# A mixture of experts that takes its experts by falling number of tokens

## The chip, the cores and the metric

The kernel runs on one core of one Trainium2 chip. The metric is the time of one execution on the device in microseconds (us); smaller is better.

## What is computed

`x` has 4 x 256 tokens of 256 numbers. First an attention-like step with a quantised product, then a mixture of experts with shared experts:

```python
x = x + xattn(layernorm(x), ctx)            # 8-bit quantised product with ctx, per batch
xf = layernorm(x)                           # 1024 tokens of 256
scores = sigmoid(xf @ gate_w.T)             # 64 experts
choice = scores + e_bias
# the 4 best of 8 groups of experts (by the sum of their two best), then the 8 best experts in them
w = scores[chosen] / sum(scores[chosen]) * 2.5
y = sum over the chosen experts e of  w[e] * ((silu(xf @ Wg[e].T) * (xf @ Wu[e].T)) @ Wd[e].T)
x = x + y + shared_expert(xf)
```

Each token goes to 8 of 64 experts, so there are 8192 pairs of token and expert. The bias of the experts is spread widely (standard deviation 0.793), so that some experts get nearly all tokens and many get none.

## The kernel before

A first part (attention, gate, choice of experts) runs over 8 chunks of 128 tokens. Then the pairs are sorted by expert. Each expert's pairs stand in a row, and each expert takes as many slots of 128 rows as it needs; an expert without tokens takes none. `counts` (lines 1020 to 1032) and `cumulate` (lines 1034 to 1041) count tokens and slots on PE with two triangular matrices: `before_f`, with a one where an expert comes before another, and `trie_bf`, with a one where it comes before it or is the same. POOL makes both at the start (lines 431, 432, 442, 443), by number of the expert. DVE makes from the sums each pair's row (`sidx`, line 838), the output's row (`yidx`, line 886) and tables of the slots' experts (lines 861 to 876). `slot_ge` and `used_ge` (lines 850, 851) hold for every slot which experts lie wholly ahead of it; their number, summed over experts by PE (line 1046), is the number of the slot's expert. `regs_ok` (line 881) tells the other engines that the tables are there.

The 8 pairs of a token have ranks 0 to 7 in the order of their rows. POOL scatters the normalised tokens into `xs`, rank by rank, 8 chunks to a rank (line 477). A slot's rows are loaded by ACT from `xs` five slots ahead (`load_rows`, line 553); ACT first waits until the highest rank that these rows hold is stored (line 555). Behind the wait stand all later instructions of ACT.

The loop runs over quads of four slots (lines 591, 917, 1110). For each slot PE turns the rows, multiplies with the gate and up weights in three terms of high and low parts (line 1095), turns the product and multiplies with the down weights (line 1134). ACT makes the high parts of the next weights (line 304), DVE the low parts (line 308), and DVE multiplies the result with the pair's weight (line 930). ACT stores four slots at a time into `ys` (line 588), at the start of the next quad.

SP loads the weights, one expert after another, into a ring of four (lines 387 to 407). For each expert it reads two values from tables (`used_expert`, line 361, and `first_slot`, line 364), waits until the low parts of the expert four places earlier are made, issues the gate and up weights (line 262), waits for and announces the load before it (line 367), waits for the outputs of the expert whose place the down weights take, issues these (line 265), and announces the down weights before them. All this is one stream in a fixed order.

POOL gathers the results (line 493), again rank by rank, 8 gathers to a rank. Before each rank it waits until the last quad that holds an output of this rank is stored (line 489). After the loop DVE adds the gathered planes up (lines 937 to 944), the last rank in four parts, and SP stores `out`.

Of the kernel before, what the change touches and what calls it, by code (L numbers as in the profile page):

```python
# [5 lines left out]
def xattn_moe_kernel(  # L6
# [14 lines left out]
    ALU = mybir.AluOpType  # L21
# [3 lines left out]
    P = 128  # L25
# [37 lines left out]
    with ctx:  # L63
        def sb(name, shape, dt=fp32):
            return ctx.enter_context(nc.sbuf_tensor(name, shape, dt))

        def sem(name):
            return ctx.enter_context(nc.semaphore(name))
# [90 lines left out]
        yidx = sb("yidx", [P, C, 8], i32)  # L159
        slot_ge = sb("slot_ge", [E, COLS])  # L160
        used_ge = sb("used_ge", [E, E + 1])
        window = sb("window", [TOPK, COLS])
        window_ge = sb("window_ge", [TOPK, COLS])

# [47 lines left out]
            sem(n) for n in ("mask_ok", "cnt_ps", "cnt_ok", "pre_ps", "off_ps", "ntl_ok", "cum_ps"))  # L212
        pos_ok, place_ok, home_ok, low_ok, need_ok, need_ps = (
            sem(n) for n in ("pos_ok", "place_ok", "home_ok", "low_ok", "need_ok", "need_ps"))
        ge_ok, slot_ps, regs_ok = (sem(n) for n in ("ge_ok", "slot_ps", "regs_ok"))
        cw_ok = sem("cw_ok")
        sh_gu, sh_act, sh_up, sh_int, sh_int_v, sh_out, sh_fin = (
# [27 lines left out]
        ATT_AFTER = {c: max(d for d in range(c) if ATT_BUFFER[d] == ATT_BUFFER[c])  # L245
                     for c in range(C) if ATT_BUFFER[c] in ATT_BUFFER[:c]}

        MADE = 18

        def loop_over_quads(eng, quads, quad):  # L250

# [20 lines left out]
        assert 2 * COLS + 2 * (E + 1) <= 512  # L272
        LOW, DELTA = H, H + P
        CNT, OFF, CUM, TOTAL = 0, P, P + E, P + E + 2
        WINDOW, NEED, TURN, TOP_ROW = 0, COLS, 2 * COLS, 2 * COLS + P

        UNITS = 2 * NS
# [137 lines left out]
        def _(pool):  # L415
# [12 lines left out]
            step(pool.memset(ident[:, :], 0.0))  # L428
            step(pool.memset(ident_bf[:, :], 0.0))
            step(pool.memset(tri_bf[:, :], 1.0))  # L430
            step(pool.memset(trie_bf[:, :], 1.0))
            step(pool.memset(before_f[:, :], 1.0))
            step(pool.memset(tie[:, :, :], 1.0))
            step(pool.memset(ones_bf[:, :], 1.0))
            step(pool.memset(ones_f[:, :], 1.0))
# [3 lines left out]
            cut(ident[:, :], [[-1, P]], 1, ALU.not_equal, 1.0)  # L439
            cut(ident_bf[:, :], [[-1, P]], 1, ALU.not_equal, 1.0)  # L440
            cut(tri_bf[:, :], [[1, P]], -1, ALU.is_gt, 0.0)
            cut(trie_bf[:, :], [[1, E]], -1, ALU.is_ge, 0.0)
            cut(before_f[:, :], [[1, E]], -1, ALU.is_gt, 0.0)
            cut(tie[:, :, :], [[1, NGROUP], [-1, NGROUP]], 0, ALU.is_gt, 0.0)
            step(pool.iota(iota_row[:, :], pattern=[[1, COLS]], base=0, channel_multiplier=0,
                           allow_small_or_imprecise_dtypes=True))
            step(pool.iota(window_end[:, :], pattern=[[P, COLS]], base=P, channel_multiplier=0,
                           allow_small_or_imprecise_dtypes=True))
            assert steps[0] == MADE

# [170 lines left out]
        def _(v):  # L621
# [185 lines left out]

            step(v.tensor_tensor(cw, scores[:, :, :], mask_bf[:, :, :], ALU.mult))
            settle()
            step(v.tensor_reduce(wsum[:, :], cw, X, ALU.add))  # L810
            settle()
            step(v.tensor_scalar(wsum[:, :], wsum[:, :], 1e-20, None, ALU.add))
            v.wait_ge(cnt_ps, 1)
            v.tensor_copy(cnt[:, :], bank[1][0:E, CNT:CNT + P]).then_inc(cnt_ok, 1)
            settle()
            step(v.reciprocal(winv[:, :], wsum[:, :]))
            v.wait_ge(cnt_ok, 1)
            step(v.tensor_scalar(ntl[:, :], cnt[:, :], 1.0 / P, (P - 1.0) / P - HALF, ALU.mult, ALU.add))
            settle()
            step(v.tensor_scalar(winv[:, :], winv[:, :], SCALE, None, ALU.mult))  # L820
            step(v.tensor_scalar(ntl[:, :], ntl[:, :], ROUND, ROUND, ALU.add, ALU.subtract))
            settle()
            v.tensor_tensor(cw, cw, winv[:, :].unsqueeze(2).to_broadcast([P, C, E]), ALU.mult).then_inc(cw_ok, 1)
            step(v.tensor_scalar(has[:, :], ntl[:, 0:1], 1.0, None, ALU.min))

            v.wait_ge(pre_ps, 1)
            v.wait_ge(off_ps, 1)
# [7 lines left out]
            for c in range(C):  # L835
# [9 lines left out]
            shared_mult(v, UNITS - 2)  # L845
            v.wait_ge(cum_ps, 1)
            step(v.tensor_copy(cum_col[:, :], bank[1][0:E, CUM:CUM + 2]))
            step(v.tensor_scalar(quads_f[:, 0:1], bank[1][0:1, TOTAL:TOTAL + 1], 1.0 / R, (R - 1.0) / R - 0.375, ALU.mult, ALU.add))
            settle()
            v.tensor_scalar(slot_ge[:, :], iota_row[0:E, :], cum_col[:, 0:1], None, ALU.is_ge).then_inc(ge_ok, 1)  # L850
            v.tensor_scalar(used_ge[:, :], iota_row[0:E, 0:E + 1], cum_col[:, 1:2], None, ALU.is_ge).then_inc(ge_ok, 1)
            step(v.tensor_tensor(pos[:, :, :], pos[:, :, :],
                                 bank[7][:, DELTA:DELTA + E].unsqueeze(1).to_broadcast([P, C, E]), ALU.add))
            step(v.tensor_reduce(low_col[:, :], bank[7][0:TOPK, LOW:LOW + P], X, ALU.min))
# [92 lines left out]
        def _(pe):  # L947
# [72 lines left out]
            def counts():  # L1020

                pe.wait_ge(mask_ok, 2)
                for c in range(C):
                    ins = pe.matmul(bank[1][0:E, CNT:CNT + P], mask_bf[:, c, :], ones_bf[:, :], start=(c == 0), stop=(c == C - 1))
                ins.then_inc(cnt_ps, 1)
                for c in range(C):
                    for d in range(c + 1):
                        ins = pe.matmul(bank[0][:, c * E:(c + 1) * E], (tri_bf if d == c else ones_bf)[:, :], mask_bf[:, d, :],
                                        start=(d == 0), stop=(d == c))
                ins.then_inc(pre_ps, 1)  # L1030
                pe.wait_ge(cnt_ok, 1)
                pe.matmul(bank[1][:, OFF:OFF + E], cnt[:, :], before_f[:, :], start=True, stop=True).then_inc(off_ps, 1)

            def cumulate():

                pe.wait_ge(ntl_ok, 3)
                pe.matmul(bank[1][0:E, CUM:CUM + 2], trie_bf[:, :], nh_bf[:, :], start=True, stop=True)
                pe.matmul(bank[1][0:1, TOTAL:TOTAL + 1], nh_bf[:, 0:1], ones_bf[0:E, 0:1], start=True, stop=True)
                pe.matmul(bank[7][:, DELTA:DELTA + E], excess[:, :], before_f[:, :], start=True, stop=True)
                pe.wait_ge(low_ok, 1)  # L1040
                pe.transpose(bank[7][0:TOPK, LOW:LOW + P], rank_low[:, :], ident[:, :]).then_inc(cum_ps, 1)

            def slot_experts():
                pe.wait_ge(ge_ok, 2)
                pe.matmul(bank[0][0:TOPK, WINDOW:WINDOW + COLS], excess[:, 0:TOPK], slot_ge[:, :], start=True, stop=True)
                rows_of = ((ones_f[0:E, 0:1], slot_ge), (has[:, 0:1], slot_ge), (ones_f[0:E, 0:1], used_ge), (ntl[:, 0:1], used_ge))
                for (a, n), (weight, beyond) in zip(SLOT_ROWS, rows_of):
                    ins = pe.matmul(bank[1][0:1, a:a + n], weight, beyond[:, :], start=True, stop=True)
                ins.then_inc(slot_ps, 1)
# [136 lines left out]
```

## Time and profile before

| | us |
|---|---|
| median of 3 runs | 372.2 |
| lowest and highest run | 370.0, 373.3 |
| span of the profiled execution | 370.1 |
| PE busy in the span | 267.1 |
| DVE busy in the span | 267.0 |
| ACT busy in the span | 168.5 |
| POOL busy in the span | 165.6 |

The span runs from the first to the last instruction of the profiled execution; what lies around it isn't shown for this execution alone. PE is TensorE, PEld its loading of weights, DVE VectorE, ACT ScalarE, POOL GpSimd, SP SyncE. A busy share is a mean over parts of the kernel that have different limits: the first 100 us are the attention and the choice of experts, then comes the loop over slots, and the last 35 us hold no matmul.

### The profile page before, as it was taken

The numbers are of one execution on the slowest core, as the hardware profiler recorded it, in microseconds if no ns is written. First come the engines' busy times: TensorE is split into PE (matmuls) and PEld (weight loads), VectorE is DVE, ScalarE is ACT, GpSimd is POOL, SyncE is SP. The second block draws the span as 40 slices with busy tenths as digits, with TensorE's granted clock in tenths as the row PEclk, the third lists the DMA queues.
The fourth block names the chain that finished last, engine by engine and source line by source line (L and its number), as shares of the span: only waits on it lengthen the run. The fifth ranks groups of instructions, "written<-read, shape, count | busy, mean of one in ns | idle before, by whom it ended". The sixth has DMA issues, their size and how long they took to land.

```text
span 370.1 us, 7966 instructions
## 1 busy us (share of the span) xinstructions
PE 267.1 (72%) x1431; PEld 217.3 (59%) x1432; DVE 267.0 (72%) x640; ACT 168.5 (46%) x407; POOL 165.6 (45%) x164
## 2 busy tenths in 40 slices
PE   0101479979959499999999996898999989990000
PEld 0001165444748388888888885687888878880000
DVE  4799779996436268888887885565788887888832
ACT  1071542310126156667766764455676666660000
POOL 5015410427777778770000000445302773788882
PEclk9999999998979889999999999798999999997555
DMA  7999960004967479799757796898948899774134
GB/s 236 409 425 428 425 265 3 0 0 141 339 236 252 159 257 333 252 299 283 228 177 245 213 273 192 263 280 257 298 128 269 265 309 294 217 224 136 57 118 137
DMA packets 49241, 86.23 MB, mean 233 GB/s; under 512 B 5676, under 2 KB 38220, under 8 KB 47180
## 3 DMA queue, kind: packets, MB, share of 16 engines
q1 hardware_dynamic: 18652, 41.10, 32.0%
q10 hardware_dynamic: 24432, 26.12, 22.3%
q0 software_dynamic: 6144, 18.88, 15.3%
q14 instruction: 10, 0.08, 0.1%
q8 instruction: 3, 0.05, 0.1%
HBM read 46.07 MB, written 40.01 MB: 233 GB/s over the span
## 4 chain that ended last, share of the span: by engine, by line
PE 35%; DMA 13%; issue 12%; POOL 11%; DVE 10%; SPq 4%; POOLq 1%; ACT 1%; ACTq 1%; DVEq 1%
PE bank L1095 14%; PE bank L1134 13%; POOL xs L477 7%; PE bank L1120 4%; PE bank L1089 3%; DMA d_ring<-w_down 3%; DMA rows<-xs 3%; DMA early_c<-w_gu 3%; POOL xw L493 2%; POOL s_int L493 2%; SPq L361 1%; DMA xs<-xw,sidx 1%; SPq L364 1%; DVE gtop L778 1%; DMA ys<-y 1%
## 5 line engine op out<-in xcount | busy, mean ns | idle before, releaser
L1134 PE MATMUL bank<-d_ring,early_c 88*128 x336 | 93.8, 404 | 6.4 <-ACT early_c L594 5.3
L308 DVE TENSOR_TENSOR gu_lo<-early_c,gu_hi 128x704 fp32r<-128x704 f32 x87 | 76.9, 884 | 1.0 <-ACT gu_hi L304 0.6
L477 POOL DMA_INDIRECT xs<-xw,sidx x64 | 66.1, 1033 | 24.1 <-issue 23.2
L493 POOL DMA_INDIRECT early<-ys,yidx x24 | 26.2, 1094 | 102.4 <-DMA ys<-y 96.0
L1134 PEld LDWEIGHTS bank<-d_ring,early_c 88*128 88x128 f32 x336 | 60.5, 198 | 19.0 <-issue 12.6
L304 ACT ACTIVATE gu_hi<-early_c 128x704 fp32r x87 | 68.0, 782 | 5.9 <-issue 5.8
L930 DVE TENSOR_SCALAR y<-bank,rows 128x256 f32<-128x256 f32 x84 | 40.6, 483 | 34.2 <-PE bank L1134 32.7
L1095 PE MATMUL bank<-gu_hi,r_hi 128*128 128x352 f32 x170 | 63.8, 375 | 0.7 <-DVE r_lo L314 0.7
L1095 PE MATMUL bank<-gu_hi,r_lo 128*128 128x352 f32 x170 | 56.2, 331 | 0.0
L1095 PE MATMUL bank<-gu_lo,r_hi 128*128 128x352 f32 x170 | 56.1, 330 | 0.0
L594 ACT ACTIVATE early_c<-bank 88x256 f32<-88x256 f32 x84 | 31.9, 380 | 49.9 <-PE bank L1120 34.0
L604 ACT ACTIVATE early_t<-bank 128x176 f32<-128x176 f32 x84 | 26.6, 317 | 39.2 <-PE bank L1095 26.6
L314 DVE TENSOR_TENSOR r_lo<-bank,r_hi 128x256 fp32r<-128x256 f32 x86 | 36.0, 419 | 10.6 <-ACT r_hi L286 9.5
L321 DVE TENSOR_TENSOR early_t<-early_t,bank 128x176 f32<-128x176 f32 x85 | 28.5, 336 | 19.4 <-ACT early_t L604 15.2
L1089 PE MATMUL bank<-ident,rows 128*128 128x128 f32 x172 | 34.4, 282 | 6.3 <-DMA rows<-xs 5.8
L1120 PE MATMUL bank<-ident,early_t 128*88 128x128 f32 x168 | 33.8, 284 | 6.7 <-DVE early_t L321 6.4
L1089 PEld LDWEIGHTS bank<-ident,rows 128*128 128x128 f32 x172 | 24.4, 147 | 17.9 <-DMA rows<-xs 6.5
L286 ACT ACTIVATE r_hi<-bank 128x256 fp32r<-128x256 f32 x86 | 32.0, 372 | 4.4 <-PE bank L1089 4.4
L1095 PEld LDWEIGHTS bank<-gu_hi,r_hi 128*128 128x128 f32 x170 | 33.3, 196 | 1.1 <-issue 0.9
L1095 PEld LDWEIGHTS bank<-gu_lo,r_hi 128*128 128x128 f32 x170 | 33.5, 197 | 0.0
L1095 PEld LDWEIGHTS bank<-gu_hi,r_lo 128*128 128x128 f32 x170 | 33.0, 194 | 0.0
L1004 PE MATMUL bank<-xfT,sgu_sb 128*128 128x512 f32 (+1 forms) x48 | 24.9, 673 | 0.5 <-ACT scores L547 0.5
(199 smaller groups left out, 291.3 us busy)
## 6 DMA issues: line engine op xcount, KB each, us to landing
ys<-late SPq DMA_DIRECT2D x16, 1024.0 KB, 23.4
rows<-xs ACTq DMA_DIRECT2D x89, 160.0 KB, 3.3
early_c<-w_gu SPq DMA_DIRECT2D x37, 352.0 KB, 3.9
ys<-y ACTq DMA_DIRECT2D x22, 512.0 KB, 4.2
d_ring<-w_down SPq DMA_DIRECT2D x36, 176.0 KB
xc<-x SPq DMA_DIRECT2D x2, 512.0 KB, 4.0
xc<-ctx_kn SPq DMA_DIRECT2D x1, 1024.0 KB, 9.3
xs<-xw,sidx POOLq DMA_INDIRECT x64
```

The source lines that it names most:

```text
L286: act.activation(r_hi[:, b, :, :], XT[b][:, 0:H].rearrange("p (k t) -> p k t", k=KB), ACT.Copy).then_inc(rhi_ok, 1)
L304: act.activation(gu_hi[:, b:b + 1, :], gu_ring[:, bass.ds(nth % R, 1), :], ACT.Copy).then_inc(ghi_ok, 1)
L308: v.tensor_tensor(gu_lo[:, b:b + 1, :], gu_ring[:, bass.ds(nth % R, 1), :], gu_hi[:, b:b + 1, :].bitcast(fp32), ALU.subtract).then_inc(glo ...
L314: v.tensor_tensor(r_lo[:, b, :, :], XT[b][:, 0:H].rearrange("p (k t) -> p k t", k=KB), r_hi[:, b, :, :].bitcast(fp32), ALU.subtract).then_ ...
L477: pool.indirect_dma_start(out=xs, out_offset=bass.IndirectOffsetOnAxis(ap=sidx[:, c, at:at + 1], axis=0), in_=xw[:, c, :], in_offset=None, ...
L493: pool.indirect_dma_start(out=back[k][:, c, :], out_offset=None, in_=ys, in_offset=bass.IndirectOffsetOnAxis(ap=yidx[:, c, at:at + 1], axi ...
L594: act.activation(iT[:, r % 2, :, :], IT[r % 2][0:I0, 0:2 * P].rearrange("p (s t) -> p s t", s=2), ACT.Copy).then_inc(iT_ok, 1)
L930: v.tensor_scalar(y[:, odd, r, :], OB[r % 2][:, 0:H], rows[:, place, bass.ds(expert + H, 1)], None, ALU.mult).then_inc(y_ok, 1)
L1089: ins = pe.transpose(XT[b][:, k * P:(k + 1) * P], rows[:, r, k * P:(k + 1) * P], ident[:, :])
L1095: ins = pe.matmul(GB[b][:, 0:GU], r[:, b, k, :], gu[:, b, k * GU:(k + 1) * GU], start=(s == 0), stop=(s == len(parts) - 1))
L1120: ins = pe.transpose(IT[b][0:I0, s * P:(s + 1) * P], inter[:, b, s * I0:(s + 1) * I0], ident[:, :])
L1134: ins = pe.matmul(OB[b][:, 0:H], iT[:, b, s, :], d_ring[:, place, s, :], start=(s == 0), stop=(s == 1))
```

## The change

The experts are taken by falling number of tokens. The two triangular matrices aren't made at the start but by DVE from the counts. Each expert's size is its count times 64 plus 63 minus its number, so that equal counts fall by number. The counts are needed along rows as well, by eight more matmuls. As the number of experts ahead of a slot is no longer the number of the slot's expert, DVE makes `slot_in` and `used_in`, with a one only for the expert that the slot belongs to (0 for slots past the end), and PE sums `num_col`, the experts' numbers, with them. DVE's order around the counts changes too. The core of the diff:

```diff
@@ pool: constants
-            step(pool.memset(trie_bf[:, :], 1.0))
-            step(pool.memset(before_f[:, :], 1.0))
-            cut(trie_bf[:, :], [[1, E]], -1, ALU.is_ge, 0.0)
-            cut(before_f[:, :], [[1, E]], -1, ALU.is_gt, 0.0)
+            step(pool.iota(rev_row[:, :], pattern=[[-1, E]], base=E - 1, channel_multiplier=0,
+            step(pool.iota(rev_col[:, :], pattern=[[0, 1]], base=E - 1, channel_multiplier=-1,
+            step(pool.iota(num_col[:, :], pattern=[[0, 1]], base=0, channel_multiplier=1,
@@ vector: counts
             step(v.tensor_tensor(cw, scores[:, :, :], mask_bf[:, :, :], ALU.mult))
             settle()
+            v.wait_ge(cnt_ps, 1)
+            step(v.scalar_tensor_tensor(size_row[:, :], OB[0][0:E, CROW:CROW + E], float(E), rev_row[:, :], ALU.mult, ALU.add))
+            step(v.tensor_scalar(size_col[:, :], bank[1][0:E, CNT:CNT + 1], float(E), rev_col[:, 0:1], ALU.mult, ALU.add))
+            settle()
+            v.tensor_scalar(before_f[:, :], size_row[:, :], size_col[:, 0:1], None, ALU.is_lt).then_inc(turn_ok, 1)
+            v.tensor_copy(cnt[:, :], bank[1][0:E, CNT:CNT + P]).then_inc(cnt_ok, 1)
+            v.tensor_scalar(trie_bf[:, :], size_row[:, :], size_col[:, 0:1], None, ALU.is_le).then_inc(turn_ok, 1)
             step(v.tensor_reduce(wsum[:, :], cw, X, ALU.add))
             settle()
             step(v.tensor_scalar(wsum[:, :], wsum[:, :], 1e-20, None, ALU.add))
-            v.wait_ge(cnt_ps, 1)
-            v.tensor_copy(cnt[:, :], bank[1][0:E, CNT:CNT + P]).then_inc(cnt_ok, 1)
-            settle()
-            step(v.reciprocal(winv[:, :], wsum[:, :]))
             v.wait_ge(cnt_ok, 1)
             step(v.tensor_scalar(ntl[:, :], cnt[:, :], 1.0 / P, (P - 1.0) / P - HALF, ALU.mult, ALU.add))
             settle()
+            step(v.reciprocal(winv[:, :], wsum[:, :]))
+            step(v.tensor_scalar(ntl[:, :], ntl[:, :], ROUND, ROUND, ALU.add, ALU.subtract))
+            settle()
             step(v.tensor_scalar(winv[:, :], winv[:, :], SCALE, None, ALU.mult))
-            step(v.tensor_scalar(ntl[:, :], ntl[:, :], ROUND, ROUND, ALU.add, ALU.subtract))
+            step(v.tensor_scalar(has[:, :], ntl[:, 0:1], 1.0, None, ALU.min))
             settle()
             v.tensor_tensor(cw, cw, winv[:, :].unsqueeze(2).to_broadcast([P, C, E]), ALU.mult).then_inc(cw_ok, 1)
-            step(v.tensor_scalar(has[:, :], ntl[:, 0:1], 1.0, None, ALU.min))
@@ vector: slots
             step(v.tensor_copy(cum_col[:, :], bank[1][0:E, CUM:CUM + 2]))
+            step(v.tensor_tensor(begin_col[:, :], bank[1][0:E, CUM:CUM + 2], nh_bf[:, :], ALU.subtract))
...
             v.tensor_scalar(used_ge[:, :], iota_row[0:E, 0:E + 1], cum_col[:, 1:2], None, ALU.is_ge).then_inc(ge_ok, 1)
+            v.wait_ge(ge_ok, 2)
+            v.scalar_tensor_tensor(slot_in[:, :], iota_row[0:E, :], begin_col[:, 0:1], slot_ge[:, :], ALU.is_ge, ALU.subtract).then_inc(ge_ok, 1)
+            v.scalar_tensor_tensor(used_in[:, :], iota_row[0:E, 0:E + 1], begin_col[:, 1:2], used_ge[:, :], ALU.is_ge, ALU.subtract).then_inc(ge_ok, 1)
@@ tensor: counts, cumulate, slot_experts
                 for c in range(C):
-                    ins = pe.matmul(bank[1][0:E, CNT:CNT + P], mask_bf[:, c, :], ones_bf[:, :], start=(c == 0), stop=(c == C - 1))
+                    pe.matmul(bank[1][0:E, CNT:CNT + P], mask_bf[:, c, :], ones_bf[:, :], start=(c == 0), stop=(c == C - 1))
+                for c in range(C):
+                    ins = pe.matmul(OB[0][0:E, CROW:CROW + E], ones_bf[:, 0:E], mask_bf[:, c, :], start=(c == 0), stop=(c == C - 1))
                 ins.then_inc(cnt_ps, 1)
...
                 pe.wait_ge(cnt_ok, 1)
+                pe.wait_ge(turn_ok, 1)
...
+                pe.wait_ge(turn_ok, 2)
                 pe.wait_ge(ntl_ok, 3)
...
-                pe.wait_ge(ge_ok, 2)
+                pe.wait_ge(ge_ok, 4)
-                rows_of = ((ones_f[0:E, 0:1], slot_ge), (has[:, 0:1], slot_ge), (ones_f[0:E, 0:1], used_ge), (ntl[:, 0:1], used_ge))
+                rows_of = ((num_col[:, 0:1], slot_in), (has[:, 0:1], slot_ge), (num_col[:, 0:1], used_in), (ntl[:, 0:1], used_ge))
```

## Rows read from the trace of the kernel before

**Rows 1.** The page: busy time by engine; PE in 40 slices, tenths

```profile
PE 267.1 (72%) x1431; PEld 217.3 (59%) x1432; DVE 267.0 (72%) x640; ACT 168.5 (46%) x407; POOL 165.6 (45%) x164
PE   0101479979959499999999996898999989990000
```

**Rows 2.** Waits of POOL: waiter <- releaser: us in total, times, longest

```profile
POOL early L493 <- DMA ys<-y: 96.0, 3, 68.7
```

**Rows 3.** Timeline, gathers: start, us, engine, line, operation, [idle before <-releaser]

```profile
235.90 1.06 POOL L493 DMA_INDIRECT early<-ys,yidx  x1 [68.71 <-DMA ys<-y]
...
312.50 1.01 POOL L493 DMA_INDIRECT xc<-ys,yidx  x1 [5.45 <-DMA ys<-y]
...
335.09 1.01 POOL L493 DMA_INDIRECT s_int<-ys,yidx  x1 [0.30 <-issue]
...
342.04 2.02 POOL L493 DMA_INDIRECT s_int<-ys,yidx  x1 [0.30 <-issue]
...
362.90 1.01 POOL L493 DMA_INDIRECT xw<-ys,yidx  x1 [0.30 <-issue]
```

**Rows 4.** Timeline, DVE after the loop: first additions and the last

```profile
336.23 6.94 DVE L939 TENSOR_TENSOR x<-x,early 128x2048 f32<-128x2048 f32 x3 [1.04 <-issue]
...
365.93 0.69 DVE L944 TENSOR_TENSOR x<-x,xw 128x512 f32<-128x512 f32 x1 [2.15 <-DMA xw<-ys,yidx]
```

**Rows 5.** Timeline, counting and slot tables, PE, DVE and POOL

```profile
74.29 0.63 PE L1024 MATMUL bank<-ones_bf,mask_bf 128*64 128x128 bf16 x8
...
74.48 0.69 DVE L810 TENSOR_REDUCE wsum<-xw 128x8 f32<-128x512 f32 x1
...
75.21 0.17 DVE L812 TENSOR_SCALAR wsum<-wsum 128x8 f32<-128x8 f32 x1
...
75.62 1.32 POOL L465 TENSOR_TENSOR s_int<-early,early_q 128x512 f32<-128x512 f32 x1 [2.18 <-ACT early_q L331]
...
75.85 1.12 DVE L820 TENSOR_SCALAR winv<-winv 128x8 f32<-128x8 f32 x1
...
77.80 0.20 DVE L828 COPY offset<-bank 128x64 f32<-128x64 f32 x1
...
82.71 0.39 DVE L851 TENSOR_SCALAR used_ge<-iota_row,cum_col 64x65 f32<-64x65 f32 x1
```

**Rows 6.** Timeline, ACT after its wait for rank 3

```profile
126.66 0.38 ACT L594 ACTIVATE early_c<-bank 88x256 f32<-88x256 f32 x1 [6.10 <-POOLq L469]
```

**Rows 7.** Timeline, DVE, line 930: slots 0, 16, 36, 44, 45, 72

```profile
113.20 0.48 DVE L930 TENSOR_SCALAR y<-bank,rows 128x256 f32<-128x256 f32 x1 [1.17 <-PE bank L1134]
...
160.46 0.48 DVE L930 TENSOR_SCALAR y<-bank,rows 128x256 f32<-128x256 f32 x1 [0.36 <-PE bank L1134]
...
208.01 0.48 DVE L930 TENSOR_SCALAR y<-bank,rows 128x256 f32<-128x256 f32 x1 [0.18 <-issue]
...
230.29 0.48 DVE L930 TENSOR_SCALAR y<-bank,rows 128x256 f32<-128x256 f32 x1
233.84 0.48 DVE L930 TENSOR_SCALAR y<-bank,rows 128x256 f32<-128x256 f32 x1 [0.78 <-PE bank L1134]
...
307.70 0.48 DVE L930 TENSOR_SCALAR y<-bank,rows 128x256 f32<-128x256 f32 x1 [0.40 <-PE bank L1134]
```

**Rows 8.** Timeline, SP: issues of gate and up weights, experts 17, 21, 23, 25

```profile
213.20 0.35 SPq L262 DMA_DIRECT2D early_c<-w_gu  x1
...
228.97 0.35 SPq L262 DMA_DIRECT2D early_c<-w_gu  x1
...
234.92 0.35 SPq L262 DMA_DIRECT2D early_c<-w_gu  x1
...
245.73 0.35 SPq L262 DMA_DIRECT2D early_c<-w_gu  x1
```

**Rows 9.** Windows: busy us (count) by engine, granted clock, DMA share, GB/s

```profile
180.00:205.00 25.00, 24.68 (x147) 21.73 (x146) 20.71 (x42) 17.24 (x44) 0.00 (x0) 1.00 0.74 230
235.00:262.00 27.00, 23.47 (x119) 20.50 (x118) 16.22 (x34) 13.40 (x33) 15.94 (x16) 0.86 0.88 272
```

More of the change, by code:

```diff
@@ L76, in xattn_moe_kernel @@
         before_f = sb("before_f", [E, E])
+        rev_row = sb("rev_row", [E, E])
+        rev_col = sb("rev_col", [E, 1])
+        num_col = sb("num_col", [E, 1])
+        size_row = sb("size_row", [E, E])
+        size_col = sb("size_col", [E, 1])
         ones_f = sb("ones_f", [P, P])
@@ L161, in xattn_moe_kernel @@
         used_ge = sb("used_ge", [E, E + 1])
+        begin_col = sb("begin_col", [E, 2])
+        slot_in = sb("slot_in", [E, COLS])
+        used_in = sb("used_in", [E, E + 1])
         window = sb("window", [TOPK, COLS])
@@ L214, in xattn_moe_kernel @@
             sem(n) for n in ("pos_ok", "place_ok", "home_ok", "low_ok", "need_ok", "need_ps"))
+        turn_ok = sem("turn_ok")
         ge_ok, slot_ps, regs_ok = (sem(n) for n in ("ge_ok", "slot_ps", "regs_ok"))
@@ L246, in xattn_moe_kernel @@
                      for c in range(C) if ATT_BUFFER[c] in ATT_BUFFER[:c]}
-        MADE = 18
+        MADE = 17
         def loop_over_quads(eng, quads, quad):
@@ L274, in xattn_moe_kernel @@
         CNT, OFF, CUM, TOTAL = 0, P, P + E, P + E + 2
+        CROW = 0
         WINDOW, NEED, TURN, TOP_ROW = 0, COLS, 2 * COLS, 2 * COLS + P
@@ L447, in _ @@
             step(pool.iota(window_end[:, :], pattern=[[P, COLS]], base=P, channel_multiplier=0,
+                           allow_small_or_imprecise_dtypes=True))
+            step(pool.iota(rev_row[:, :], pattern=[[-1, E]], base=E - 1, channel_multiplier=0,
+                           allow_small_or_imprecise_dtypes=True))
+            step(pool.iota(rev_col[:, :], pattern=[[0, 1]], base=E - 1, channel_multiplier=-1,
+                           allow_small_or_imprecise_dtypes=True))
+            step(pool.iota(num_col[:, :], pattern=[[0, 1]], base=0, channel_multiplier=1,
                            allow_small_or_imprecise_dtypes=True))
@@ L819, in _ @@
             settle()
-            step(v.tensor_scalar(winv[:, :], winv[:, :], SCALE, None, ALU.mult))
+            step(v.reciprocal(winv[:, :], wsum[:, :]))
             step(v.tensor_scalar(ntl[:, :], ntl[:, :], ROUND, ROUND, ALU.add, ALU.subtract))
             settle()
+            step(v.tensor_scalar(winv[:, :], winv[:, :], SCALE, None, ALU.mult))
+            step(v.tensor_scalar(has[:, :], ntl[:, 0:1], 1.0, None, ALU.min))
+            settle()
             v.tensor_tensor(cw, cw, winv[:, :].unsqueeze(2).to_broadcast([P, C, E]), ALU.mult).then_inc(cw_ok, 1)
-            step(v.tensor_scalar(has[:, :], ntl[:, 0:1], 1.0, None, ALU.min))
             v.wait_ge(pre_ps, 1)
```

## The prediction

> **What bounds the kernel now.** I read the busy shares first. PE is busy for 267 of 370.1 us, but its last four slices are empty [rows 1]: the last 35 us belong to something else. The waits of POOL say to what. Three times POOL waited for stores of ys, 96.0 us in all [rows 2], and the timeline of the gathers (line 493) shows one more such wait, the last one that is long, ending at 312.50. From there 32 gathers, those of ranks 4 to 7, follow each other without a hole to 362.90 [rows 3]; the last addition starts 3.0 us after that one, and the span ends at 370.1 [rows 4]. So the end is set by one event, the store that lets POOL begin rank 4, and by the number of gathers then left.
>
> Which store that is follows from the routing. I routed the reference's own inputs in numpy as the reference does: 34 experts have tokens, in 84 slots of 128 rows. In order of number, the last output of ranks 0 to 7 lies in quads 10, 11, 14, 15, 17, 18, 18, 20. The trace agrees: the first gather starts at 235.90, 5.6 us after slot 44 (the first past quad 10), and rank 4 at 312.50, 4.8 us after slot 72 (the first past quad 17) [rows 3, 7]. I call y(n) the start of the multiplication of line 930 for slot n. Its steady pace is (208.01 - 160.46) / 20 = 2.38 us a slot, from slot 16 to 36 [rows 7].
>
> Two stretches miss that pace. Slots 0 to 16 take 47.3 us in place of 38.1 [rows 7]: ACT stands 6.1 us behind POOL's scatter, because slot 8, loaded five slots ahead, is the first that holds rank 3 [rows 6]. And from slot 43 the weights are late. Experts 26 to 39 have one slot each, but for one, and SP issues weight loads at 4.07 us an expert there ((245.73 - 213.20) / 8) [rows 8], against 2.38 us that a slot takes.
>
> **The change, part by part.** *Setup:* POOL swaps two memsets and two cuts for three iotas at the very start. PE has nothing to do in the first slice [rows 1], since it waits for data; that covers the swap, and it costs nothing (well under 1 us without the cover).
>
> *Counting:* PE gets eight more matmuls ahead of the count's semaphore. The eight that stand there take 0.63 us with 128 columns [rows 5]; with 64 I take 0.35 (0.2 to 0.6). DVE now waits for them before its sum of weights, where the old order hid the wait behind that 0.69 us reduction: about 0.85 us exposed. Then come two reads of PSUM and two comparisons; a small copy from PSUM takes 0.20, a small tensor_scalar 0.17 [rows 5], and overlapped issue makes some 0.6 us of the four. One old cost moves: line 820 took 1.12 us where line 812, of the same shape, took 0.17, and it ended at 76.97, just after POOL's multiplication (75.62 + 1.32 = 76.94) [rows 5]. In the new order before_f, a tensor_scalar on SBUF, stands there, and everything behind it (now with the 0.69 us reduction and the normalisation of weights) starts from 76.97. Counted through, the offset copy moves from 77.80 to 79.8: +2.0 us. Were before_f not held, it would be +1.0. 
>
> *Slot tables:* one subtraction, then slot_in and used_in ahead of PE's wait. used_ge takes 0.39 [rows 5]; for the two more I take 0.6 (0.4 to 0.9). Both shifts delay the register tables and so the first slot: y(0) = 113.2 + 2.6 = 115.8 (bounds 114.6 to 116.3). Scatters start 2.0 later too, which nothing then waits for (next).
>
> *The order itself, front:* sorted, the experts have 8, 7, 6, 5, 5, 5, 4, 4, 4, 3, 3, 3 slots, then five of 2 (slots 57 to 66), then seventeen of 1 (67 to 83). The order by count is exact in fp32 (962 x 64 + 63 is far below 2^24), so that the order isn't what it says can be left out. Rank r is first needed at slots 0, 7, 14, 20, 25, 30, 35, 43. In the trace rank 3's scatter was done by 126 [rows 6], with slot 8 waiting; now it is needed when slot 20 is loaded, near 150. The rank wait goes. Of the 9.2 us lost there I take back these 6.1 and 1.1 for the start after the stall, and keep 2.0 (0 to 3) for a loop that starts beside scatters: 16 slots in 40.1 us, y(16) = 155.9, 4.6 earlier than before. At 2.38, without single-slot experts, y(64) = 155.9 + 48 x 2.38 = 270.1.
>
> *The order itself, back:* now SP's stall stands at the end, and it is longer: 17 single experts in a row, where before there were 9 with a double among them. The template is before: slot 39 was the first single; y(36) = 208.01, SP issued the load four experts on at 213.20, 5.2 us later, and the one four more on at 228.97, 15.8 us later; y(45) = 233.84 came 4.9 us after that [rows 7, 8]. Now slot 67 is the first single, so y(72) = y(64) + 5.2 + 15.8 + 4.9 = 296.0. Eight more experts at 4.07 give y(80) = 328.6. Before, y(72) was 307.70 [rows 7].
>
> *The order itself, gathers:* sorted, the last quads of ranks 0 to 7 are 6, 10, 15, 17, 17, 18, 19, 20. Ranks 0 to 2 are out of the way in time. Rank 3 now ends in quad 17 as well, so from y(72) on five ranks are left, 40 gathers, where before there were four. Rank 3 starts 5.2 us after y(72) (mean of the two lags above), at 301.2. A rank takes (335.09 - 312.50) / 2 = 11.3 us [rows 3], so ranks 3 to 5 end at 335.1; rank 6's store (quad 19) is there at 328.6 + 5.2 = 333.8. Rank 6 thus starts at 335.1; before, 335.09 [rows 3]. What follows is the same: gathers at 2.02 us while DVE adds up (342.04 beside the additions from 336.23) [rows 3, 4], and 35.0 us from rank 6's start to the end. Sum: 335.1 + 35.0 = 370.1 us, the span of before. The profiled span is 2.1 us below the median of the three runs, 372.2 (370.0 to 373.3), so I say 372.2.
>
> So 11.7 us gained at y(72) pay for one rank of gathers more. Both ways from slot 72 to rank 6 (gathers, weights) end within 1.3 us of each other, so a faster one alone brings nothing.
>
> **The rivals.** *The weights keep up better (faster).* Before gathers began, SP took (234.92 - 213.20) / 6 = 3.62 us an expert [rows 8]. If it kept that and began right behind y(64) and its 0.5 us [rows 7] in place of 5.2 later, y(72) = 270.1 + 0.5 + 4 x 3.62 + 4.9 = 290.0, rank 6 would start at 329.1 and the end come at 364.1, in runs 366.2. For it: ten slots of double experts stand ahead, in which SP has 4.8 us for each. Against it: before, SP was 5.2 us late at this point too, with a double expert just ahead, and now rank 2's gathers start at 275.
>
> *Gathers slow the weights (slower).* The two steps while rank 0 was gathered took 5.4 us each, (245.73 - 234.92) / 2 [rows 8]. Here rank 2 runs from 276 to 287 and ranks 3 to 5 from 302 without a hole. With two steps at 5.4, four at 3.62 and six at 5.4, the last load is issued at 275.3 + 57.7 = 333.0. A y followed its load by 4.9 us, so y(80) = 337.9, rank 6 starts at 343.1, and the end is 378.1, in runs 380.2. At p us an expert y(80) is 280.2 + 12 p; from p = 4.45 on rank 6's store comes 3.7 us (1%) behind the forecast's 335.1, and this decides. Against it: the mean of before, 4.07, holds such steps too.
>
> *PE's clock falls in the run of singles (slower).* With stalls the granted clock was 0.86 of full from 235 to 262, and 1.00 from 180 to 205 [rows 9]; the lower level is 1.2 GHz. A slot wholly at that level takes at most 2 x 2.38 = 4.76 us, 0.7 more than its weights; over 13 stalled slots that is 9.0 us: 379.1, in runs 381.2. It decides once the lower level holds for over 0.4 of them (3.7 of 9.0). Against it: at 0.86 the stretch still ran at the pace of its loads. The Trainium skill (TensorE: Matmul & The Clock Gate, "HAM oscillation") warns of just this, a clock that drops whenever matmuls wait for data; the 0.86 bears it out in part.
>
> **How the numbers follow.** Under 1% a measurement of this kernel can't tell from no change: 368.5 to 375.9. Forecast (weights at 3.6 to 4.45 us an expert): 0.46. Weights keep up: 0.20. Gathers slow them: 0.22. Clock: 0.12. So faster 0.20, same 0.46, slower 0.34. The range runs from the fast rival to the slow ones, 366 to 382; below 366 and above 382 I leave 0.2. The forecast's own range is 368 to 376.
>
> **What would show it.** Slot 0's multiplication near 115.8; no ACT wait behind POOL near slot 4; y(64) near 270; a pace of 4 us from slot 70 on; the first waits of POOL before ranks 0 to 3 only; rank 3 from 301 and rank 6 from 335. Wrong if y(80) is far from 329, if POOL waits after rank 3, or if singles run at 2.4.

## The result, and the profile after

The changed kernel takes 380.5 us (median of 4 runs, 378.2 to 383.3) against 372.4 for the kernel before: ratio 1.024 [1.019, 1.029], so 8.1 us slower. A second set of runs (after_again, below) gave 379.3 against 372.3. The profiled execution took 378.2 us and its span is 376.5; before it was 370.1. I compare spans with spans and medians with medians.

The page of the changed kernel, busy time by engine, PE in 40 slices, and its granted clock:

```profile
PE 266.4 (71%) x1439; PEld 215.6 (57%) x1440; DVE 268.9 (71%) x647; ACT 168.7 (45%) x407; POOL 164.6 (44%) x163
...
PE   0103289769859999999999999999996679490000
...
PEclk9999999987969999999999999999999696986555
```

PE has as much to do as before (266.4 us, [rows 1]: 267.1). The hole that stood in the middle of the loop has moved to its end: slices 31 to 35. The last four slices are empty, as before.

Timeline of the changed kernel, DVE, the multiplication that was line 930 and is line 951 now: slots 0, 16, 64, 69, 70, 71, 72 and 80 (the counterpart of [rows 7]):

```profile
114.42 0.48 DVE L951 TENSOR_SCALAR y<-bank,rows 128x256 f32<-128x256 f32 x1 [0.43 <-PE bank L1159]
...
154.00 0.48 DVE L951 TENSOR_SCALAR y<-bank,rows 128x256 f32<-128x256 f32 x1 [0.37 <-PE bank L1159]
...
271.28 0.48 DVE L951 TENSOR_SCALAR y<-bank,rows 128x256 f32<-128x256 f32 x1 [0.42 <-PE bank L1159]
...
284.27 0.48 DVE L951 TENSOR_SCALAR y<-bank,rows 128x256 f32<-128x256 f32 x1
...
288.32 0.48 DVE L951 TENSOR_SCALAR y<-bank,rows 128x256 f32<-128x256 f32 x1
...
295.66 0.48 DVE L951 TENSOR_SCALAR y<-bank,rows 128x256 f32<-128x256 f32 x1 [0.58 <-issue]
299.51 0.48 DVE L951 TENSOR_SCALAR y<-bank,rows 128x256 f32<-128x256 f32 x1 [1.24 <-PE bank L1159]
...
332.36 0.48 DVE L951 TENSOR_SCALAR y<-bank,rows 128x256 f32<-128x256 f32 x1 [0.88 <-PE bank L1159]
```

Slots 16 to 64 run at (271.28 - 154.00) / 48 = 2.44 us each. From slot 69 on the single experts stall: 4.1, 7.3 and 3.9 us for the next three, and (332.36 - 299.51) / 8 = 4.1 us a slot after that.

Timeline of the gathers of the changed kernel (line 505, the counterpart of [rows 3]): the first of rank 3, the last of rank 5 and the first of rank 6:

```profile
303.97 1.01 POOL L505 DMA_INDIRECT xc<-ys,yidx  x1 [16.02 <-DMA ys<-y]
...
334.83 1.01 POOL L505 DMA_INDIRECT late<-ys,yidx  x1 [0.30 <-issue]
...
341.20 1.17 POOL L505 DMA_INDIRECT s_int<-ys,yidx  x1 [5.35 <-DMA ys<-y]
```

The last line is new. Before, rank 6 followed rank 5 without a wait, at 335.09 [rows 3]; in this execution POOL stands 5.35 us for quad 19's store and begins rank 6 at 341.20. A second profile of the same kernel begins rank 6 at 341.06 without such a wait (after_again, below): there the gathers themselves came that late. From rank 6 to the end it is 35.3 us, as before (35.0).

Who was late in this execution is told by the chain of waits of the changed kernel, from 276 on (start, us, what):

```profile
283.83 6.59 DMA d_ring<-w_down
...
291.04 0.44 SPq L371
...
291.88 0.27 SPq L374
...
329.00 1.77 PE bank L1120 x6
...
331.96 8.37 DMA ys<-y
```

and by SP's issues of gate and up weights, experts 21, 24, 25 and 33 (the counterpart of [rows 8]):

```profile
276.26 0.35 SPq L271 DMA_DIRECT2D early_c<-w_gu  x1
...
286.49 0.35 SPq L271 DMA_DIRECT2D early_c<-w_gu  x1
...
293.86 0.35 SPq L271 DMA_DIRECT2D early_c<-w_gu  x1
...
327.07 0.35 SPq L271 DMA_DIRECT2D early_c<-w_gu  x1
```

SP works through one list: it announces one expert's down weights when they have landed (6.59 us after their issue; SP itself stood at most 2.2 us for such a landing), then reads expert number and slot for the next two experts (four loads at lines 371 and 374, of which two are shown), and only then, at 293.86, starts the next transfer, 7.4 us after the one before. Experts 21 to 33 take 50.8 us, 4.23 each. PE stands on this chain only from 328.35 on. The last line of the chain is the store of quad 19, which took 8.37 us to land.

### The profile page after: what moved, and what is told of

It is laid out like the page before. It is cut to its first block, busy times and chain, and to the rows that moved or that the text cites. A ratio compares the mean times of both kernels' runs of the same rounds, so it can differ in the third digit from the quotient of the medians.

```text
span 376.5 us, 7991 instructions
## 1 busy us (share of the span) xinstructions
PE 266.4 (71%) x1439; PEld 215.6 (57%) x1440; DVE 268.9 (71%) x647; ACT 168.7 (45%) x407; POOL 164.6 (44%) x163
## 4 chain that ended last, share of the span: by engine, by line
PE 36%; DMA 21%; DVE 11%; issue 7%; SPq 5%; POOL 4%; ACTq 2%; ACT 1%; POOLq 1%; DVEq 0%
PE bank L1120 15%; PE bank L1159 13%; DMA rows<-xs 7%; DMA d_ring<-w_down 6%; DMA early_c<-w_gu 5%; PE bank L1145 4%; PE bank L1114 4%; SPq L371 2%; DMA ys<-y 2%; POOL xw L505 2%; POOL s_int L505 2%; DVE gtop L790 1%; SPq L374 1%; POOLq L63 1%; DMA xw<-ys,yidx 1%
## 5 line engine op out<-in xcount | busy, mean ns | idle before, releaser
L1159 PE MATMUL bank<-d_ring,early_c 88*128 x336 | 92.0, 397 | 0.5 <-issue 0.2
L331 DVE TENSOR_TENSOR early_t<-early_t,bank 128x176 f32<-128x176 f32 x85 | 28.5, 336 | 32.3 <-ACT early_t L616 28.6
L606 ACT ACTIVATE early_c<-bank 88x256 f32<-88x256 f32 x84 | 32.1, 382 | 41.1 <-PE bank L1145 32.6
L1145 PE MATMUL bank<-ident,early_t 128*88 128x128 f32 x168 | 34.2, 286 | 15.2 <-DVE early_t L331 14.9
L1145 PEld LDWEIGHTS bank<-ident,early_t 128*88 128x88 f32 x168 | 17.6, 125 | 20.4 <-DVE early_t L331 19.5
```

Source lines behind the costliest of these rows:

```text
L606: act.activation(iT[:, r % 2, :, :], IT[r % 2][0:I0, 0:2 * P].rearrange("p (s t) -> p s t", s=2), ACT.Copy).then_inc(iT_ok, 1)
L1145: ins = pe.transpose(IT[b][0:I0, s * P:(s + 1) * P], inter[:, b, s * I0:(s + 1) * I0], ident[:, :])
L1159: ins = pe.matmul(OB[b][:, 0:H], iT[:, b, s, :], d_ring[:, place, s, :], start=(s == 0), stop=(s == 1))
```

## Experiments

Two explanations compete for the slow run of single experts. *SP's list:* each turn costs what its waits and register loads add up to, whatever else goes on. *Gathers:* ranks 2 to 5 are gathered at the same time and slow the weights and the stores. A third cost is separate: the counting and comparing at the front. In the diffs, line numbers are left out.

**The price of comparing (num_order).** All added instructions run, but the counts are multiplied by zero, so the experts come by number again.

```diff
-  ... OB[0][0:E, CROW:CROW + E], float(E), rev_row[:, :], ALU.mult, ALU.add
+  ... OB[0][0:E, CROW:CROW + E], 0.0, rev_row[:, :], ALU.mult, ALU.add
-  ... bank[1][0:E, CNT:CNT + 1], float(E), rev_col[:, 0:1], ALU.mult, ALU.add
+  ... bank[1][0:E, CNT:CNT + 1], 0.0, rev_col[:, 0:1], ALU.mult, ALU.add
```

> The changed kernel with the counts multiplied by 0 in both sizes, so that only the experts' numbers are left: every instruction of the change runs, and the order is by number again. Theory (the order itself costs the 8 us): within 1.5 us of the kernel before, 371 to 374 us, slot 0 near 114.5, the wait for rank 3 back near slot 4, and 32 gathers without a hole at the end. Rival (the added counting and the new order of DVE's instructions cost it): 378 or more, near the changed kernel's 380.5.

Measured: 374.5 us against 372.7, ratio 1.0066 [1.0022, 1.0109], which is 2.5 us of 372.7 (0.8 to 4.1). Timelines of this kernel, ACT where it meets rank 3, and DVE at slot 72:

```profile
128.44 0.38 ACT L606 ACTIVATE early_c<-bank 88x256 f32<-88x256 f32 x1 [4.77 <-POOLq L481]
...
310.41 0.48 DVE L951 TENSOR_SCALAR y<-bank,rows 128x256 f32<-128x256 f32 x1 [0.40 <-PE bank L1159]
```

The rank wait is back (4.77 us; before 6.10 [rows 6]) and slot 72 comes 2.7 us after that of before [rows 7]. So the comparing costs some 2.5 us, and the rest of the 8.1 comes from the order itself.

**No gathers of ranks 3 to 5 (no_gathers).** Their gathers and additions are left out, so the output lacks these ranks; weights, slots and stores are untouched.

```diff
-                for c in range(C):
+                for c in range(C if k not in (3, 4, 5) else 0):
...
-            for k in range(TOPK - 1):
+            for k in (0, 1, 2, 6):
```

> The changed kernel without the gathers of ranks 3 to 5 and their three additions (this part of the result is left out). Asked is only the run of single experts, slots 67 to 83. Theory A (SP's own chain of waits, register loads and landings sets the pace): the loads' spacing from the one of slot 67 + 4 on stays at 4.0 to 4.3 us, y(80) at 331 to 334. Theory B (gathers crowd the transfers): spacing falls to 3.4 to 3.7, y(80) to 324 to 328, and the store of quad 19 lands in under 6 us in place of 8.4.

Measured: 374.0 us in a single execution, span 371.9. Its timeline: DVE at slots 64 and 80, SP's loads of experts 21 and 33, POOL's first gather of rank 6:

```profile
273.56 0.48 DVE L951 TENSOR_SCALAR y<-bank,rows 128x256 f32<-128x256 f32 x1 [0.43 <-PE bank L1159]
...
278.54 0.35 SPq L271 DMA_DIRECT2D early_c<-w_gu  x1
...
326.71 0.35 SPq L271 DMA_DIRECT2D early_c<-w_gu  x1
...
330.82 0.48 DVE L951 TENSOR_SCALAR y<-bank,rows 128x256 f32<-128x256 f32 x1
...
336.91 1.24 POOL L505 DMA_INDIRECT s_int<-ys,yidx  x1 [46.74 <-DMA ys<-y]
```

This kernel reached slot 64 2.3 us later, so I count from there. Rank 6 begins 63.35 us after y(64); in the changed kernel it is 69.92, and 68.87 in its second profile. The gathers thus cost 5.5 to 6.6 us. Against the first profile 3.8 of them lie in the loop (y(64) to y(80) takes 57.3, not 61.1; all of it behind slot 72, which comes 28.6 us after y(64) here, 28.2 there) and 2.7 between y(80) and rank 6 (6.1, not 8.8). Against the second it is 5.0 and 0.5, so this split isn't firm. The pace of the loads fell from 4.23 to 48.17 / 12 = 4.01 us an expert; for the eight behind expert 25, issued while ranks 3 to 5 were gathered, from 4.15 to 3.78. Both theories thus have a part: most of an expert's 4 us stays without the gathers, as the first had it, but the gathers lengthen it, and quad 19's store landed sooner, as the second had it. The windows of the two kernels over the same stretch show what they share (length, busy us and count of PE, PEld, DVE, ACT, POOL, then granted clock, DMA share, GB/s); first the changed kernel:

```profile
290.00:303.00 13.00, 8.81 (x38) 7.62 (x37) 4.96 (x12) 4.40 (x11) 0.00 (x0) 0.74 0.72 218
303.00:320.00 17.00, 14.02 (x65) 11.80 (x64) 9.18 (x18) 7.14 (x18) 12.37 (x13) 0.80 0.91 272
```

and without the gathers:

```profile
303.00:320.00 17.00, 13.69 (x72) 11.93 (x71) 9.52 (x21) 8.16 (x21) 0.00 (x0) 0.89 0.77 231
```

The DMA engines are busy 0.91 of the stretch with the gathers, 0.77 without.

**SP's list, one edit at a time.** In *late_announce* SP announces an expert's down weights one expert later, so it no longer stands before their landing:

```diff
-            announce(d_in, 2, 1, down_there)
...
-                        announce(d_in, (r - 1) % R, i + (1 if r == 0 else 2), down_there)
+                        announce(d_in, (r - 2) % R, i + (1 if r < 2 else 2), down_there)
...
+            announce(d_in, R - 2, rings + 1, down_there)
```

> The changed kernel; SP announces each expert's down weights one expert later, so that it no longer waits for a landing that is under way before it issues the next gate and up weights. Theory A (SP's serial chain sets the pace): spacing in the run of singles falls from 4.1 to about 3.5, y(80) from 332 to 326, and the time from 380.5 to 373 to 376. Theory B (transfers are crowded, whoever issues them): spacing 4.0 or more and 379 to 382.

In *one_load* a ring's expert numbers and slots come by two loads of five registers, in place of ten of one value:

```diff
-                    e, first = used_expert(i * R + R), first_slot(i * R + 1)
+                    sp.load(ring_experts, used_tab[0:1, bass.ds(i * R + R, R + 1)])
+                    sp.load(ring_firsts, first_tab[0:1, bass.ds(i * R + 1, R + 1)])
```

> The changed kernel; SP reads the tables for a whole ring of four experts with two loads of five registers in place of ten single loads. Theory A (SP's serial chain; the chain of waits shows about 12% of 276 to 341 in these loads): spacing falls by 0.5 to 0.8, the time to 373 to 377. Theory B (crowded transfers): the loads' time only becomes waiting for landings, spacing 4.0 or more and 379 to 382.

Measured: late_announce 376.9 us against 372.7, ratio 1.014 [1.005, 1.023]; one_load 378.7 against 372.7, 1.019 [1.007, 1.030]. SP's waits from 276 to 340 (waiter, releaser: us in total, times, longest), in the changed kernel:

```profile
SPq L378 <- DMA early_c<-w_gu: 8.7, 7, 2.0
SPq L378 <- DMA d_ring<-w_down: 6.8, 8, 2.2
```

in late_announce:

```profile
SPq L378 <- DMA early_c<-w_gu: 11.2, 10, 2.1
```

and in one_load:

```profile
SPq L378 <- DMA early_c<-w_gu: 19.6, 12, 4.0
SPq L378 <- DMA d_ring<-w_down: 13.3, 10, 3.5
```

In late_announce the wait for down weights is gone, at 46.94 / 12 = 3.91 us an expert, between what its two theories said. In one_load the pace hardly moved, 50.4 / 12 = 4.20: what SP saved on loads it spent waiting for landings (32.9 us in place of 15.5). A list in series moves its wait to the next link when one link gets shorter.

**Both edits together (both_sp).**

```diff
+ the edit of late_announce
+ the edit of one_load
```

> The changed kernel with both edits of SP's stream at once (later announcement of the down weights, two table loads for each ring). Theory A (SP's stream is a chain of landings and register loads, and each edit alone only moves the wait to the other link): spacing of the loads in the run of singles falls to 3.2 to 3.5, y(80) 9 us earlier, but then five ranks of gathers behind quad 17 set the end: 371 to 375. Theory B (transfers are crowded): 3.8 or more and 376 to 379, as with the later announcement alone.

Measured: 375.9 us against 372.9, ratio 1.010 [1.001, 1.020], span 372.3. Timeline, SP's loads of experts 21 and 33, then POOL, the first of rank 6:

```profile
277.69 0.33 SPq L271 DMA_DIRECT2D early_c<-w_gu  x1
...
319.35 0.33 SPq L271 DMA_DIRECT2D early_c<-w_gu  x1
...
337.12 3.03 POOL L511 DMA_INDIRECT s_int<-ys,yidx  x1 [0.30 <-issue]
```

Now an expert takes 41.66 / 12 = 3.47 us, with all gathers in place. Edits to SP's list alone take 0.76 us off an expert, where leaving out the gathers took 0.22 off; for the eight loads behind expert 25 it is 0.70 and 0.37. SP's list is the larger part, though not all: 3.47 is still more than the 2.44 of a slot, and SP now waits 26.2 us for gate and up weights between 276 and 340. Slot 80 comes 5.5 us earlier (326.86; the expectation had 9), and rank 6 doesn't wait for a store any more. But it begins only at 337.1, since five ranks, 40 gathers, stand behind quad 17 without a hole (rank 3 from 304.42 on). The second of the forecast's two ways to rank 6 is real, and takes over as soon as the first is shorter; in the second profile of the changed kernel it decides without any edit.

This run also speaks on PE's clock. Its windows, of the same two stretches as above:

```profile
290.00:303.00 13.00, 9.79 (x42) 8.17 (x41) 5.58 (x13) 4.55 (x12) 0.20 (x1) 0.74 0.93 289
303.00:320.00 17.00, 14.23 (x80) 11.56 (x78) 11.12 (x22) 8.82 (x22) 12.23 (x12) 1.00 0.92 291
```

Up to 303 the clock granted is 0.74 again, but from 303 to 320 it is 1.00 for 0.80, so these windows alone don't part the clock from the stall. The chain of the changed kernel, shown above, does: from 276 to 327 it holds SP and landings of weights and no work of PE. Behind that PE stands on it with 0.65 us and the 1.77 us at 329.00, with a granted clock of 0.53 from 328 to 331, near the lower level of 1.2 GHz; six matmuls of that line took 0.96 at 269.18, with a clock of 1.00 from 260 to 270. So the clock cost this execution about 1 us on its way to rank 6, by my estimate, and did not set the pace of the singles. In the second profile the chain to rank 3 has such a piece as well, 1.79 us at 297.84, 0.8 us too long.

**The same edits without the new order (before_both_sp).** Both edits of SP, on the kernel before.

> The kernel before (by number) with both edits of SP's stream. The stall between slots 43 and 52 (12 us) shrinks to 4 to 7 us; as y(72) opens the 32 last gathers, the time falls by as much: 365 to 369. If the crowded transfers make the stall: 371 to 373.

Measured: 370.1 us against 372.9, ratio 0.990 [0.982, 0.998], a smaller gain than expected. What the two edits take away cost the old order nearly 3 us, and the new one some 4 (379.3 or 380.5, in other sets of runs, to the 375.9 of both_sp). It is no peculiarity of the change, which made the run of singles longer and put it last.

**Only the order of the singles.** If it is the long run at the end that costs, then moving singles forward must help, with everything else of the change in place. *spread* multiplies counts up to 128 by five, so some singles come between larger experts and nine are left in a row at the end. *mix* sorts a single of n tokens as if it had 4n + 150, which leaves three at the end; it needs ten small DVE instructions in place of two. The core of mix (spread: without the lift, and with 4.0 for 3.0):

```diff
+  size_row = (count <= 128) * 3.0
+  lift_row = size_row * 50.0
+  size_row = (size_row + 1.0) * count
+  size_row = size_row + lift_row
-  size_row = count * 64 + rev_row
+  size_row = size_row * 64 + rev_row
... the same for size_col
```

> The changed kernel with another key: counts up to 128 (the single-slot experts) are multiplied by 5 before sorting, so that 8 of the 17 singles stand among the large experts (last quads of ranks 0 to 7: 6, 8, 12, 15, 17, 18, 19, 20, by routing the inputs) and a run of 9 is left at the end. Four small DVE operations more, about 1 us. Theory (the long run of singles at the end costs the time): y(72) near 287 to 291, y(80) near 318, rank 6 starts near 327, time 364 to 369, below the kernel before. Rival (five ranks of gathers behind quad 17 set the end, whatever the weights do): rank 3 early, but 372 or more.

> The changed kernel with singles keyed as 4 x count + 150, so that they stand between the experts of 2 to 5 slots and only three are left at the end (last quads of ranks 0 to 7: 6, 8, 12, 15, 17, 18, 19, 20). Theory (a run of singles late in the loop costs the time, through y(72) and the stores of quads 17 to 19): slots 44 to 83 lose under 10 us to weights, y(80) 312 to 320, 362 to 368 and below the spread key's 371. Rival (the last ranks of gathers set the end in any sorted order): no better than the spread key, 370 to 373.

Measured: spread 371.2 us against 372.9, ratio 0.995 [0.991, 0.999]; mix 364.1 against 372.3, 0.977 [0.965, 0.989]. Mix came out as its theory said; spread missed the 364 to 369 of its own, and the rival's 372 too. Timeline of spread, DVE at slots 72 and 80 and POOL at the first gather of rank 6:

```profile
295.10 0.48 DVE L957 TENSOR_SCALAR y<-bank,rows 128x256 f32<-128x256 f32 x1 [0.41 <-PE bank L1165]
...
327.44 0.48 DVE L957 TENSOR_SCALAR y<-bank,rows 128x256 f32<-128x256 f32 x1 [0.86 <-PE bank L1165]
...
334.23 1.01 POOL L505 DMA_INDIRECT s_int<-ys,yidx  x1 [6.77 <-DMA ys<-y]
```

and of mix, DVE at slots 64, 72 and 80 and POOL at the first gathers of ranks 4 and 6:

```profile
273.46 0.48 DVE L964 TENSOR_SCALAR y<-bank,rows 128x256 f32<-128x256 f32 x1 [0.41 <-PE bank L1172]
...
293.25 0.48 DVE L964 TENSOR_SCALAR y<-bank,rows 128x256 f32<-128x256 f32 x1 [0.41 <-PE bank L1172]
...
298.13 1.01 POOL L507 DMA_INDIRECT xc<-ys,yidx  x1 [9.15 <-DMA ys<-y]
...
317.88 0.48 DVE L964 TENSOR_SCALAR y<-bank,rows 128x256 f32<-128x256 f32 x1
...
324.55 1.01 POOL L507 DMA_INDIRECT s_int<-ys,yidx  x1 [0.30 <-issue]
```

Slots 64 to 72 and 72 to 80 of mix take 19.8 and 24.6 us; in the changed kernel 28.2 and 32.9. Rank 6 begins 16.7 us earlier and the same 35.2 us follow it. Spread kept its nine singles in a row, and in them the old stall: 32.3 us from slot 72 to 80, where a faster stretch had been expected. By the routing, spread and mix have the same last quads for all ranks (the expectations name them), so between them the run of singles at the end is what differs, beside four more small instructions in mix: with nine in a row POOL stands 6.77 us for quad 19's store and rank 6 begins at 334.23, with three at 324.55. So the run at the end costs, and falling order as such need not. Against the changed kernel, though, both orders differ in one thing more: rank 3 ends in quad 15 in place of 17, so that only four ranks are left behind quad 17. Were there three ranks and not two between 298.13 and rank 6 of mix, at the forecast's 11.3 us each, rank 6 would begin near 332, by my estimate; some 7 of its 16.7 us thus hang on the earlier rank 3 as well. No run parts the two.

In the same set of runs mix is 15.2 us faster than the changed kernel, and 8.2 faster than the kernel before.

**Order and list together.** *spread_both_sp* and *mix_both_sp* add the two SP edits to these, and *after_again* is the changed kernel once more, beside mix.

> The spread key together with both edits of SP's stream. If weights still hold the end with the spread key, 360 to 364; if the gathers do, no change against the spread key alone (364 to 369).

> The same key with both edits of SP's stream. If weights still stall the loop, 3 to 6 us below the mixed key alone, 358 to 364; if nothing of them is left in the path, equal to it.

> The changed kernel unedited, on the same chip as the two above, since its four runs lay 5 us apart: 378 to 383, 1.5 to 3% above the kernel before.

Measured: spread_both_sp has a median of 369.4 us against 372.9, but its ten runs lie from 363.5 to 372.3, too far apart to place it against spread: undecided. (Its four lowest, up to 367.0, give 0.978 against the kernel before.) mix_both_sp takes 362.7 against 372.3, ratio 0.975 [0.967, 0.983], the fastest version here, and within the interval of mix: once the run at the end is short, SP's list has little left to give. after_again took 379.3, ratio 1.020 [1.012, 1.029], so the result holds in a second set of runs. Its profile has a span of 376.2, slot 64 at 272.19 and slot 80 at 334.46. Timeline, DVE at slot 72 and POOL at the first gathers of ranks 3 and 6:

```profile
301.56 0.48 DVE L951 TENSOR_SCALAR y<-bank,rows 128x256 f32<-128x256 f32 x1 [1.22 <-PE bank L1159]
...
307.24 1.01 POOL L505 DMA_INDIRECT xc<-ys,yidx  x1 [17.99 <-DMA ys<-y]
...
341.06 1.01 POOL L505 DMA_INDIRECT s_int<-ys,yidx  x1 [0.30 <-issue]
```

Here rank 3 starts 3.3 us later than in the first profile, ranks 3 to 5 take until 341, and rank 6 follows without a wait. Quad 19's store was issued at 334.08, so it landed in under 7 us. The same kernel reaches rank 6 by the store in one execution and by the gathers in the other, at the same time to 0.2 us.

## Why the prediction missed

It said no change (span 370.1, runs 372.2); it came out 6.4 us above that in span, and 8.1 slower than before in runs, inside the range of 366 to 382. The step that failed in both profiles is y(72): the stall of the first singles was put at 25.9 us and took 28.2 and 29.4. In the first profile a second one failed, the lag of rank 6's store behind y(80), put at 5.2 us and measured at 8.8. Step by step:

- *Comparing, +2.6 us to y(0):* the sum roughly held, its split only in part. num_order gives 2.5 us. y(0) came at 114.42 for the 115.8 forecast, and lies between 114.4 and 117.3 in the profiles of this order. But in this execution the hold by POOL fell on another instruction. Timeline of the changed kernel, POOL and DVE:

```profile
71.95 1.54 POOL L477 TENSOR_TENSOR s_int<-early,early_q 128x512 f32<-128x512 f32 x1 [2.11 <-ACT early_q L341]
...
72.38 1.67 DVE L820 TENSOR_TENSOR xw<-scores,mask_bf 128x512 f32<-128x512 f32 x1
...
74.46 0.25 DVE L826 TENSOR_SCALAR before_f<-size_row,size_col 64x64 f32<-64x64 f32 x1
```

  The forecast had before_f held; POOL's multiplication is over by 73.49, and before_f takes 0.25. The product of scores and mask, which ran beside it, took 1.67 us where the trace of before has 0.69 (1.64 in after_again). From the mask's end (72.34 now, 73.72 before) to the offset copy it is 4.86 us, before 4.08: +0.8 where +2.0 was forecast. In other executions the forecast's own case is there. From num_order, where POOL's multiplication runs from 75.16 to 76.44:

```profile
75.19 1.29 DVE L826 TENSOR_SCALAR before_f<-size_row,size_col 64x64 f32<-64x64 f32 x1
```

  So it is in no_gathers, late_announce and both_sp (1.31 each). In num_order, no_gathers and both_sp it is 5.7 us from the mask's end to the offset copy, +1.6. Which instruction meets POOL's multiplication changes from one profile to the next. The rest of the shift to y(0) arises behind the copy, and where was not tried. The Trainium skill (SBUF — State Buffer, "Who interferes with whom") also says that a VectorE instruction with two SBUF inputs contends with a GpSimd instruction that reads SBUF; line 820 agrees, 1.67 beside 0.69.
- *Front of the new order:* the mechanism was right, and the rank wait is gone from ACT's waits. That y(64) came near its forecast was in part luck: y(16) was 154.00 (forecast 155.9), 1.9 early, and 48 slots at 2.44 us in place of 2.38 then took 3.1 more, so y(64) was 271.28 (270.1).
- *Start of the stall:* right, at slot 69 or 70; SP's load of expert 21 came 4.98 us behind y(64) (forecast 5.2).
- *y(72) = y(64) + 5.2 + 15.8 + 4.9:* this term was too small, in both profiles. Its template lay ahead of the first gather of the kernel before (235.90 [rows 3]); here rank 2 was being gathered as the singles began, the four loads took 17.6 us for 15.8, and y(64) to y(72) was 28.2 for 25.9 (29.4 in after_again). In late_announce and both_sp, with the same gathers, it is 25.8 and 25.9: the excess goes when SP no longer waits for down weights to land. That rank 2's gathers lengthen this landing is argued, not tried.
- *Eight experts at 4.07:* right, 32.85 us for 32.6 (32.90 in after_again). Without the gathers of ranks 3 to 5 it is 28.7, so the 4.07 of before already held some of their cost, as the prediction said.
- *Rank 6's store 5.2 us behind y(80):* in the first profile the largest miss, 8.8 us. The mean of two lags of before was taken for the lag of any store, and in both of those POOL stood waiting, with no gather under way [rows 3]. The store of quad 19 was issued at 331.96, while rank 5 was gathered until 334.83, and took 8.37 us to land. With POOL waiting and nothing gathered beside that store it is 6.1 in no_gathers and 6.8 in spread; in after_again rank 6 began 6.6 us behind y(80), and this store was not what it waited for. So 5.2 was too short even without gathers, and that the gathers beside it made the rest of the 8.8 is argued, not shown.
- *Ranks 3 to 5 end at 335.1:* too early, as y(72) was late. In the first profile rank 5's last gather began at 334.83, so that rank 6 could have followed at 336.1. In the second they ended at 341.

For the first profile the sum closes by the store: +1.2 at y(64), +2.3 and +0.3 to y(80), +3.6 of lag, less the 1.3 by which that store was to come ahead of rank 5's end, is 6.1: rank 6 at 341.2, not 335.1. With 0.3 more behind it this is the 6.4 of the spans. For the second it closes by the gathers: +2.1 at y(64), +3.5 to y(72), +0.5 to rank 3, -0.1 for three ranks, is 6.0: rank 6 at 341.06. That two sums with different terms come out alike is chance. What they share is the late y(72), and two ways so close that one or the other decides.

The profiled execution of the changed kernel, 378.2 us, is the lowest of its four runs, 2.3 below their median; that is why the medians lie further apart than the spans.

The rival "gathers slow the weights" had the right sign and nearly the right size (378.1 in span, 380.2 in runs), by the wrong arithmetic. Its price of 5.4 us a load is not there (4.23, under the 4.45 from which it was to decide); the loss came by the first singles and, in one profile, by the lag of a store, both of which it had left as they were. Its chance of 0.22 was too small beside 0.46 for a forecast that stood 1.3 us from tipping over. "The weights keep up" found no support: 4.23 us, not 3.62. PE's clock did fall, to 0.74 in the first stall, as the Trainium skill (TensorE: Matmul & The Clock Gate, "HAM oscillation") warns for matmuls that wait for data long enough, and the trace agrees so far; but PE's busy time is no longer than before, and the pieces of PE on the chain, in either profile, are only about 1 us longer than at the full clock, by the estimate above. A run that changes the clock alone was not tried, so a small part of it stays open, as does how the gathers' 3.8 to 5.0 us in the loop share out among single transfers.

## What to carry to other kernels

A sort that is good for the front of a loop also decides what stands at its end: items that cost one load for one unit of work should stand between items that give the loader time, not in one run where the last gathers wait for the last stores. It also sets how many ranks of gathers are left at the end. Where two paths reach the same event within a us or two, take the lag of each from a stretch with the same transfers beside it, and give the chance of their tipping over more weight than a sum that just closes. A second profile of the same kernel shows whether the path read from the first is the one that always decides; here it was not. In a list that one queue works through in series, shorten the wait and the overhead together: each alone gave 4.20 and 3.91 us an expert, both 3.47.

## What the hardware showed that I had not expected

A load of five registers costs SP less than five loads of one, but not by much: by the medians ten values take 2.2 us in two loads and 3.6 in ten. Loads from the table of first slots, in nanoseconds (least, median, most), in the changed kernel and in one_load:

```profile
L374 SPq TENSOR_LOAD <-first_tab x41: 262/270/1394, 106.3 to 337.3; - x41
...
L407 SPq TENSOR_LOAD <-first_tab x8: 1067/1070/2005, 129.7 to 327.4; - x8
```

From the table of experts the medians are 0.44 and 1.15 us. Two loads of five serve a whole ring of four experts, as in one_load; the changed kernel stood from 290.9 to 293.8 for four single ones, with the steps around them. And the landing of one kind of transfer moves widely: stores of y took 4.2 us in the median before, 6.1 at most, and 8.37 for the one store on which the end hung in the first profile.
